# Causal attention in an exact-split kernel: the mask of the row maxima split between VectorE and TensorE

## The chip, the cores and the metric

One core of one Trainium2 chip runs the whole program. The metric is the device time in microseconds (us), as the median of several runs of the same kernel.

## The reference, cut to what matters

The program is a two-layer block on x of 1024 rows by 512: attention, a gated feed-forward, an autocorrelation layer and a second gated feed-forward, each with a layer norm before and after. Only the attention is touched here: 32 query heads of 16 columns, 8 groups of 4 heads that share one key and value head, and a causal mask.

```python
scores = jnp.einsum('bhqd,bhkd->bhqk', q, k)
causal = jnp.triu(jnp.ones((t, t), dtype=bool), 1)
scores = jnp.where(causal[None, None], -jnp.inf, scores)
weights = jax.nn.softmax(scores * (1.0 / HD ** 0.5), axis=-1)
ctx = jnp.einsum('bhqk,bhkd->bhqd', weights, v)
return jnp.dot(ctx, Wo) + bo
```

## The kernel before

Queries and keys are each split into three bfloat16 pieces. Six products of pieces are stacked into 96 rows of contraction (`QROWS`), so that one matmul gives a score that is as good as one in float32.

The softmax needs the maximum of each row before it needs the weights. So the scores are made twice. The first time (`scores`, L1574 and after) they stand with the queries on the partitions, and VectorE takes the maximum over the keys (`row_max`, L1457 and after). The maxima are split in three bfloat16 pieces, transposed by a DMA, and put as three more rows under the queries. The second time (`scores_t`, L1600 and after) they stand with the keys on the partitions; the three rows subtract the maximum, ScalarE takes the exponential (L1565), GpSimd clears the upper triangle of the diagonal block (L1448), and TensorE forms the weighted sums with V (`weighted`, L1630).

**Units.** The row maxima are cut into units, each one bank of 512 float32 scores and one reduction of VectorE. A tile of 128 queries `qt` has, by `row_units`: for the keys in front of the last 512, one unit per head (512 wide, no mask, called whole below); for the rest, whose width is w = 128, 256, 384 or 512, as many heads in one bank as fit. So a row of w = 384 or 512 is alone in its bank (tiles 2, 3, 6, 7), and rows of 128 or 256 are packed by four or by two (tiles 0, 1, 4, 5). A group has 38 units: 16 whole, 16 alone with the diagonal, 6 packed.

**Mask.** Where a row has the diagonal in it, a second matmul adds the mask to its last 128 columns (L1597): the stationary operand is an identity `ident16`, the moving one a `strip` of 128 columns that holds -1e30 above the diagonal. This is done 32 times per group, for the 16 rows alone and for 16 packed ones.

**Banks.** Outside of a first stretch, the units take turns in two banks of PSUM: the matmul of unit u waits until VectorE has taken unit u - 2 (`s_taken`, L1591). In the first stretch (group 0 and six tiles of group 1, ahead of the loop over groups) there are four banks.

**Order.** `pe_group` runs over the key tiles kt = 0 to 7 and puts, slot by slot, one score of the first kind (of a later group, query tile 7 - kt) before one of the second kind, and the weighted sums of the key tile before at fixed slots (`SUM_SLOTS`). Step kt = 0 makes the units of tile 7, kt = 1 those of tile 6, kt = 4 of tile 3, kt = 5 of tile 2. TensorE, VectorE and ScalarE each run their list in order. The loop over groups is a hardware loop for groups 1 to 4, where the values of the waits come out of a register; the other groups are written out.

**Other users.** `row_b` is a row of 512 float32 on each partition. It holds the bias `bo`, loaded by SyncE in `sp_early` after group 0 (L396), and later other rows. VectorE needs the bias first after the attention (`after_attention`, L616). `scales0` waits until three loads have come, two of scales and this one.

Of the kernel before, what the change touches and what calls it, by code (L numbers as in the profile page):

```python
# [5 lines left out]
P = 128  # L6
# [10 lines left out]
NEG = -1.0e30  # L17
# [80 lines left out]
def build(nc, x_in, Wq, Wkv, Wo, bo, gate_t, up_t, down_t, gate_s, up_s, down_s,  # L98
          gate_w, up_w, down_w_in, gate_a, gate_b, up_a, up_b, down_a, down_b, dft, power, inverse, out):
    with ExitStack() as ctx:  # L100
# [48 lines left out]
        vcur = room(196, [NT, 32])  # L149
        strip = room(197, [P], BF16)  # L150
        ident16 = room(197.25, [P], BF16)
# [79 lines left out]

        pool_passed, sp_passed = sem("pool_passed"), sem("sp_passed")
        dve_chain, late_chain, pool_chain = sem("dve_chain"), sem("late_chain"), sem("pool_chain")
# [75 lines left out]

        row_b = sb("row_b", [P, D], F32)  # L310
        sc0 = sb("sc0", [P, 4, N0])
        ex0 = sb("ex0", [P, 4, N0])
# [79 lines left out]
        def sp_early(sp):  # L392

            sp.dma_start(sc0[:, 0, :], gate_s.rearrange("(n p) -> p n", p=P), allow_slow_non_contiguous=True).then_inc(rows_loaded, 16)
            sp.dma_start(sc0[:, 1, :], up_s.rearrange("(n p) -> p n", p=P), allow_slow_non_contiguous=True).then_inc(rows_loaded, 16)
            sp.dma_start(row_b[:, :], bo.rearrange("(a d) -> a d", a=1).broadcast_to([P, D])).then_inc(rows_loaded, 16)  # L396

# [346 lines left out]
        def scales0(dve, link):  # L744

            dve.wait_ge(rows_loaded, 48)
            exponent(link, ex0[:, 0, :], sc0[:, 0, :], 2.0 ** -40)
# [644 lines left out]
        def sp_group(sp, g, shape, upper=0, w0=()):  # L1393
# [18 lines left out]
            if shape == G - 2:  # L1412
                sp.wait_ge(st_ready, 32 * (G - 2))
                hidden_load(sp, 2)
                hidden_load(sp, 3)
            if shape == G - 1:
                hidden_store(sp, 2, 6)
                hidden_store(sp, 3, 7)
                hidden_store(sp, 4, 8)
# [21 lines left out]
        def pool_group(pool, g, shape):  # L1441

            for kt in range(NT):
# [10 lines left out]
                if kt == (NORM_STEP if shape < G - 1 else LAST_NORM_STEP) and shape > 0:  # L1454
                    normalise(pool, g - 1)

        def row_max(dve, g, pos, before=None):  # L1457

            qt = row_tile(pos)
            for u, (heads, k0, k1, diagonal) in enumerate(row_units(qt), units_before(pos)):  # L1460
                dve.wait_ge(s_ready, UNITS * g + u + 1)
                h, n, w = heads[0], len(heads), k1 - k0
                to, t = (mx, qt) if k0 == 0 else (mx2, qt - NT // 2)
                if n == 1:
                    nc.vector.reduce_max(to[:, h, t:t + 1], s_bank(g, u)[:, 0:w], mybir.AxisListType.X).then_inc(s_taken, 1)  # L1465
                else:
                    nc.vector.reduce_max(to[:, h:h + n, t:t + 1], s_bank(g, u)[:, 0:n * w].rearrange("p (n w) -> p n w", n=n),  # L1467
                                         mybir.AxisListType.X).then_inc(s_taken, 1)
                if before is not None and u < units_before(pos) + 4:
                    max_piece(dve, before, u - units_before(pos))  # L1470
# [104 lines left out]
        def scores(pe, g, pos, piece, first):  # L1575
# [8 lines left out]
            if i == 0:  # L1584
# [5 lines left out]
                elif not first or u >= 2:  # L1590
# [3 lines left out]
            last = nc.tensor.matmul(to, qt6[0:QROWS, g % RING, heads[i], qt * P:(qt + 1) * P],  # L1594
                                    kt6[0:QROWS, g, k0:k1], start=True, stop=not diagonal)
            if diagonal:
                last = nc.tensor.matmul(to[:, w - P:w], ident16[:, :], strip[:, :], start=False, stop=True)  # L1597
            if i == len(heads) - 1:
# [125 lines left out]
        def _(pool):  # L1724
# [7 lines left out]
            nc.gpsimd.affine_select(out=strip[:, :], in_=strip[:, :], compare_op=ALU.is_ge, fill=NEG,  # L1732
                                    base=0, pattern=[[-1, P]], channel_multiplier=1).then_inc(strip_ready, 1)
            nc.gpsimd.memset(ident16[:, :], 0.0).then_inc(ident_zero, 1)
# [22 lines left out]
        def _(dve):  # L1757
# [21 lines left out]
            lora_pieces(dve, link)  # L1779

            for j in range(1 + ND):
                if j > ND - EARLY_TILES:
# [199 lines left out]
```

## Time and profile before

| | us |
|---|---|
| median of 3 runs | 833.57 |
| lowest and highest | 830.57, 833.69 |
| the profiled execution | 828.82 |
| its span | 826.8 |
| attention stage (early maxima, then the loop over 8 groups) | about 87 to 400 |
| one group in the hardware loop | 35.1 |

The span runs from the first to the last instruction; 2.0 us of the profiled execution lie around it. The attention stage begins with a stretch of maxima alone, and then goes group by group. After about 400 us the feed-forward and the autocorrelation follow, which the diff touches only by where the bias row is loaded.

### The profile page before, as it was taken

The numbers are of one execution on the slowest core, as the hardware profiler recorded it, in microseconds if no ns is written. First come the engines' busy times: TensorE is split into PE (matmuls) and PEld (weight loads), VectorE is DVE, ScalarE is ACT, GpSimd is POOL, SyncE is SP. The second block draws the span as 40 slices with busy tenths as digits, with TensorE's granted clock in tenths as the row PEclk, the third lists the DMA queues.
The fourth block names the chain that finished last, engine by engine and source line by source line (L and its number), as shares of the span: only waits on it lengthen the run. The fifth ranks groups of instructions, "written<-read, shape, count | busy, mean of one in ns | idle before, by whom it ended". The sixth has DMA issues, their size and how long they took to land.

```text
span 826.8 us, 15372 instructions
## 1 busy us (share of the span) xinstructions
PE 722.7 (87%) x5381; PEld 431.0 (52%) x5402; DVE 621.6 (75%) x1307; ACT 352.0 (43%) x684; POOL 283.0 (34%) x335
## 2 busy tenths in 40 slices
PE   0897789999999999988799997899989999799994
PEld 0563233443434434323356665567667767677772
DVE  6725997777677686977599999986797896878703
ACT  0232216656566565765024345345443533533321
POOL 4034331121213212133125562657435334343331
PEclk9999869999999999989999999999999999999998
DMA  8699976845546443446342486613581111121100
GB/s 208 198 222 286 275 183 142 158 102 118 135 95 124 110 87 74 140 135 191 90 101 55 96 200 145 164 27 105 95 166 27 27 40 27 27 52 20 34 27 25
DMA packets 141540, 93.66 MB, mean 113 GB/s; under 512 B 112444, under 2 KB 119484, under 8 KB 141168
## 3 DMA queue, kind: packets, MB, share of 16 engines
q1 hardware_dynamic: 135032, 76.09, 39.7%
q10 hardware_dynamic: 6208, 11.28, 4.4%
q0 software_dynamic: 240, 5.51, 3.3%
q8 instruction: 36, 0.59, 0.3%
q14 instruction: 24, 0.20, 0.1%
HBM read 48.73 MB, written 29.04 MB: 94 GB/s over the span
## 4 chain that ended last, share of the span: by engine, by line
PE 62%; DVE 11%; ACT 7%; DMA 6%; POOL 6%; issue 5%; SPq 3%; ACTq 0%; POOLq 0%; DVEq 0%
PE ps L1275 20%; PE ps L1297 10%; PE ps L1630 9%; PE ps L1594 7%; PE ps L1607 6%; DVE mx L1465 6%; PE ps L1253 5%; PE ps L1146 3%; DMA qp_d<-arena 2%; ACT arena L1565 2%; POOL arena L1101 2%; POOL arena L1095 2%; DVE mx L1467 1%; DMA arena<-in_L_attn_Wkv_dram 1%; ACT arena L986 1%
## 5 line engine op out<-in xcount | busy, mean ns | idle before, releaser
L1275 PE MATMUL ps<-arena 128*128 128x256 f16 (+1 forms) x1952 | 230.7, 274 | 0.5 <-ACT arena L986 0.5
L1275 PEld LDWEIGHTS ps<-arena 128*128 128x128 f16 (+1 forms) x1952 | 193.0, 100 | 41.1 <-issue 1.7
L1565 ACT ACTIVATE arena<-ps 128x1024 f32<-128x1024 f32 (+7 forms) x256 | 159.6, 651 | 107.0 <-PE ps L1607 103.0
L1465 DVE TENSOR_REDUCE mx<-ps 128x1 f32<-128x512 f32 (+1 forms) x256 | 156.5, 653 | 34.0 <-PE ps L1597 19.4
L1095 POOL TENSOR_TENSOR arena<-arena 128x256 f32<-128x256 f32 (+1 forms) x100 | 83.1, 831 | 221.8 <-ACT arena L986 218.5
L1594 PE MATMUL ps<-arena 96*128 (+4 forms) x384 | 129.6, 351 | 24.4 <-DVE mx L1465 7.9
L1297 PE MATMUL ps<-arena 128*128 128x512 f16 (+2 forms) x467 | 118.8, 383 | 19.9 <-POOL arena L1101 18.3
L1607 PE MATMUL ps<-arena 99*128 (+4 forms) x384 | 122.4, 337 | 8.8 <-ACT arena L1565 7.3
L1448 POOL TENSOR_SCALAR_AFFINE_SELECT arena<-arena 128x512 f32<-128x512 f32 x64 | 41.9, 655 | 210.6 <-ACT arena L1565 210.6
L1594 PEld LDWEIGHTS ps<-arena 96*128 96x128 bf16 (+1 forms) x384 | 38.2, 100 | 110.2 <-issue 48.1
L1630 PE MATMUL ps<-arena 128*32 128x256 f32 (+1 forms) x1280 | 82.6, 366 | 4.7 <-POOL arena L1448 4.2
L1101 POOL TENSOR_TENSOR arena<-arena 128x256 f16<-128x256 f32 (+1 forms) x100 | 82.9, 830 | 0.0
L1297 PEld LDWEIGHTS ps<-arena 128*128 128x128 f16 (+1 forms) x488 | 45.8, 98 | 60.6 <-POOL arena L1101 23.8
L985 ACT ACTIVATE arena<-ps,gs 128x256 f32<-128x256 f32 (+1 forms) x44 | 20.9, 474 | 112.1 <-PE ps L1275 112.1
L985 ACT ACTIVATE arena<-ps,sc 128x256 f32<-128x256 f32 x56 | 26.6, 475 | 88.6 <-PE ps L1275 88.5
L1607 PEld LDWEIGHTS ps<-arena 99*128 (+1 forms) x384 | 36.5, 99 | 49.7 <-ACT arena L1565 18.7
L1597 PE MATMUL ps<-arena 128*128 128x128 bf16 x256 | 56.9, 229 | 0.0
L1467 DVE TENSOR_REDUCE mx<-ps 128x2 f32<-128x512 f32 (+1 forms) x48 | 32.8, 690 | 30.3 <-PE ps L1597 30.0
L1058 POOL TENSOR_TENSOR arena<-arena 128x512 f32<-128x512 f32 (+1 forms) x22 | 29.1, 1332 | 72.2 <-ACT arena L937 72.1
L1253 PE MATMUL ps<-arena 128*128 128x256 f16 (+1 forms) x384 | 46.4, 279 | 6.9 <-POOL arena L1077 5.7
L1630 PEld LDWEIGHTS ps<-arena 128*32 128x32 f32 x1280 | 31.8, 109 | 36.6 <-issue 14.8
L1253 PEld LDWEIGHTS ps<-arena 128*128 128x128 f16 x384 | 37.9, 100 | 16.6 <-POOL arena L1077 6.5
(163 smaller groups left out, 841.2 us busy)
## 6 DMA issues: line engine op xcount, KB each, us to landing
arena<-qp_d SPq DMA_DIRECT2D x48, 128.0 KB, 4.8
lora_d<-arena ACTq DMA_DIRECT2D x20, 256.0 KB, 5.9
arena<-lora_d SPq DMA_DIRECT2D x10, 512.0 KB, 5.6
w1n_d<-arena SPq DMA_DIRECT2D x10, 512.0 KB, 3.8
arena<-rec_d SPq DMA_DIRECT2D x28, 128.0 KB, 2.7
qp_d<-arena SPq DMA_DIRECT2D x12, 256.0 KB, 8.0
w1dn_d<-arena SPq DMA_DIRECT2D x4, 704.0 KB
arena<-in_L_ffn_down_w_dram SPq DMA_DIRECT2D x4, 688.0 KB, 4.1
```

The source lines that it names most:

```text
L985: nc.scalar.activation(sg[0:h, b, :], ps[0:h, b, 0:CH], ACT.Silu, scale=gate[0:h, ht:ht + 1]).then_inc(sg_ready, 1)
L1095: nc.gpsimd.tensor_tensor(hs[0:h, b, :], sg[0:h, b, :], u_sb[0:h, b, :], ALU.mult).then_inc(hs_ready, 1)
L1101: nc.gpsimd.tensor_tensor(hid[0:h, 1, b, :], hs[0:h, b, :], hid[0:h, 0, b, :], ALU.subtract).then_inc(hid_ready, 1)
L1253: last = nc.tensor.matmul(to, lhs(w, kt), rhs(r, kt), start=(kt, w, r) == (parts[0], 0, 0), stop=(kt, w, r) == (parts[-1], 1, 0))
L1275: last = nc.tensor.matmul(ps[0:h, b, CH * o:CH * (o + 1)], w(t[0])[:, kt, ht * P:ht * P + h], xt[:, c, t[1], kt, :], start=(kt, t) == (0, ...
L1297: last = nc.tensor.matmul(ps[:, y_bank(k, i), :], hid[0:h, t[0], b, i * P:(i + 1) * P], down[0:h, ht, :], start=ht == 0 and t == terms[0], ...
L1465: nc.vector.reduce_max(to[:, h, t:t + 1], s_bank(g, u)[:, 0:w], mybir.AxisListType.X).then_inc(s_taken, 1)
L1565: nc.scalar.activation(probs[:, kt % 2, h, kt * P:T], st_bank(h).rearrange("p b n -> p (b n)")[:, kt * P:T], ACT.Exp, scale=HD ** -0.5).th ...
L1594: last = nc.tensor.matmul(to, qt6[0:QROWS, g % RING, heads[i], qt * P:(qt + 1) * P], kt6[0:QROWS, g, k0:k1], start=True, stop=not diagonal)
L1597: last = nc.tensor.matmul(to[:, w - P:w], ident16[:, :], strip[:, :], start=False, stop=True)
L1607: last = nc.tensor.matmul(st_bank(h)[:, b, q0 - b * 512:512], kt6[0:QROWS + MROWS, g, kt * P:(kt + 1) * P], qt6[0:QROWS + MROWS, g % RING, ...
L1630: last = nc.tensor.matmul(o_bank[32 * h:32 * h + 32, b, q0 - b * 512:q1 - b * 512], vcur[:, kt, :], probs[:, kt % 2, h, q0:q1], start=kt = ...
```

## The change

A diagonal row that is alone in its bank gets no mask matmul any more. VectorE takes its maximum with another instruction instead: `tensor_tensor_reduce` adds the strip to the scores on the way and keeps the maximum in an accumulator output. It also writes the sums, which nobody reads, as bfloat16 into `junk`, two halves of `row_b`. The strip grows from 128 to 512 columns, so that the last w columns of it fit a row of width w. Packed rows keep TensorE's product with the last 128 columns of the strip, and VectorE's `reduce_max`. Since both halves of `junk` are written in turn, each new instruction waits until the one two before it is done, and a `sem_inc` ahead of it carries the waits. The bias is loaded into `row_b` only when all maxima are taken.

```diff
-        strip = room(197, [P], BF16)
+        strip = room(79, [D], BF16)
...
+        junk = row_b[:, :].bitcast(BF16).rearrange("p (i n) -> p i n", i=2)
...
+        def first_bias(sp):
+
+            sp.wait_ge(rows_loaded, 32)
+            sp.wait_ge(s_taken, UNITS * G)
             sp.dma_start(row_b[:, :], bo.rearrange("(a d) -> a d", a=1).broadcast_to([P, D])).then_inc(rows_loaded, 16)
...
-            dve.wait_ge(rows_loaded, 48)
+            dve.wait_ge(rows_loaded, 32)
...
             if shape == G - 1:
+                first_bias(sp)
                 hidden_store(sp, 2, 6)
...
+        SINGLES = [u for u, (heads, _, _, diagonal) in enumerate(one for pos in range(NT) for one in row_units(row_tile(pos)))
+                   if diagonal and len(heads) == 1]
...
-                if n == 1:
+                if n == 1 and diagonal:
+                    at = SINGLES.index(u)
+                    if at >= 2:
+                        dve.wait_ge(s_taken, UNITS * g + SINGLES[at - 2] + 1)
+                    elif not isinstance(g, int) or g > 0:
+                        dve.wait_ge(s_taken, UNITS * (g - 1) + SINGLES[at - 2] + 1)
+                    dve.sem_inc(dve_passed)
+                    nc.vector.tensor_tensor_reduce(
+                        out=junk[:, at % 2, 0:w], in0=s_bank(g, u)[:, 0:w], in1=strip[:, D - w:D], scale=1.0, scalar=3.0 * NEG,
+                        op0=ALU.add, op1=ALU.max, accum_out=to[:, h, t:t + 1]).then_inc(s_taken, 1)
+                elif n == 1:
...
-                                    kt6[0:QROWS, g, k0:k1], start=True, stop=not diagonal)
-            if diagonal:
-                last = nc.tensor.matmul(to[:, w - P:w], ident16[:, :], strip[:, :], start=False, stop=True)
+                                    kt6[0:QROWS, g, k0:k1], start=True, stop=not diagonal or len(heads) == 1)
+            if diagonal and len(heads) > 1:
+                last = nc.tensor.matmul(to[:, w - P:w], ident16[:, :], strip[:, D - P:D], start=False, stop=True)
...
             nc.gpsimd.affine_select(out=strip[:, :], in_=strip[:, :], compare_op=ALU.is_ge, fill=NEG,
-                                    base=0, pattern=[[-1, P]], channel_multiplier=1).then_inc(strip_ready, 1)
+                                    base=D - P, pattern=[[-1, D]], channel_multiplier=1).then_inc(strip_ready, 1)
...
+            dve.wait_ge(strip_ready, 1)
             for j in range(1 + ND):
```

## Rows read from the trace of the kernel before

**Rows 1.** The page: busy time, and the chain that ended last by engine.

```profile
PE 722.7 (87%) x5381; PEld 431.0 (52%) x5402; DVE 621.6 (75%) x1307; ACT 352.0 (43%) x684; POOL 283.0 (34%) x335
...
PE 62%; DVE 11%; ACT 7%; DMA 6%; POOL 6%; issue 5%; SPq 3%; ACTq 0%; POOLq 0%; DVEq 0%
```

**Rows 2.** Busy time by stretch: before the loop; in the loop. Then granted clock.

```profile
100.00:105.00 5.00, 3.89 (x15) 0.99 (x14) 5.00 (x10) 0.59 (x1) 1.26 (x1) 0.79 1.02 351
...
240.00:260.00 20.00, 18.36 (x188) 8.51 (x184) 13.20 (x24) 10.90 (x22) 5.59 (x7) 1.00 0.46 108
```

**Rows 3.** Chain of work ahead of the loop: start, us, what.

```profile
87.53 2.40 DVE mx L1465 x4
...
117.79 1.81 DVE mx L1467 x3
```

**Rows 4.** Chain of work in one group: by line, then in order of time.

```profile
by line: PE ps L1630 26.0%; PE ps L1594 23.3%; PE ps L1607 14.9%; issue 12.6%; DVE mx L1465 8.9%; ACT arena L1565 6.9%; PE ps L1597 3.9%; ACT arena L1550 1.9%; DVE mx L1467 1.9%; POOL arena L1448 1.7%; PE ps L1130 1.2%; ACTq L1562 0.1%; POO
...
229.41 1.05 ACT arena L1565
...
231.12 0.06 PE ps L1597
...
231.75 0.70 DVE mx L1465
...
234.50 0.02 issue
234.53 0.57 DVE mx L1465
...
251.70 0.57 DVE mx L1465
```

**Rows 5.** Timeline of that group: start, us, engine, what [idle before it].

```profile
227.38 6.32 DVE L1465 TENSOR_REDUCE mx<-ps 128x1 f32<-128x512 f32 x10 [0.25 <-PE ps L1597]
...
229.36 0.10 PEld L1594 LDWEIGHTS ps<-arena 96*128 x1 [0.24 <-DVE mx L1465]
...
229.41 3.99 ACT L1565 ACTIVATE arena<-ps 128x1024 f32<-128x1024 f32 x4
...
236.18 0.17 DVE L1478 COPY mm<-mx 128x16 f32<-128x16 f32 x1
236.26 0.17 DVE L1479 TENSOR_TENSOR mm<-mx 128x16 f32<-128x16 f32 x1
```

**Rows 6.** Groups of instructions, shapes apart: count, busy us, mean ns, idle before.

```profile
L1465 DVE TENSOR_REDUCE mx<-ps 128x1 f32<-128x512 f32 x192 | 125.0, 686 | 18.8 <-PE ps L1594 13.3 <-PE ps L1597 4.7
L1465 DVE TENSOR_REDUCE mx<-ps 128x1 f32<-128x384 f32 x64 | 34.4, 552 | 15.3 <-PE ps L1597 14.6
...
L629 DVE TENSOR_TENSOR arena<-ps,row_b 128x512 f32<-128x512 f32 x16 | 10.9, 682 | 35.6 <-PE ps L1297 35.5
...
L834 DVE MATCH_VALUE_LOAD arena<-arena 128x8 f32 x8 | 0.7, 92 | 0.3
...
L1019 ACT ACTIVATION_READ_ACCUMULATOR etop<-arena,ntop 128x1 f32 x8 | 1.5, 186 | 0.0
```

**Rows 7.** Chain of work, GpSimd released by ScalarE behind a carried wait.

```profile
257.29 0.39 ACT arena L1565
...
257.85 0.63 POOL arena L1448
```

**Rows 8.** SyncE's queue in the last group, the bias row's load and use.

```profile
377.13 0.78 SPq L466 DMA_DIRECT2D arena<-lora_d  x1
383.49 2.44 SPq L1364 DMA_DIRECT2D arena<-arena  x4
...
L396 SPq DMA_DIRECT2D row_b<-in_L_attn_bo_dram x1: 1340/1340/1340, 153.0 to 153.0; - x1
...
L616 DVE TENSOR_TENSOR arena<-ps,row_b x6: 673/682/693, 402.5 to 434.3; 128x512 f32<-128x512 f32 x6
```

**Rows 9.** GpSimd at the start: the instruction after strip and identity.

```profile
9.82 0.70 POOL L1740 DMA_DIRECT2D w0g_d<-in_L_ffn_gate_t_dram  x1 [7.09 <-DMA arena<-in_L_attn_x_dram]
```

More of the change, by code:

```diff
@@ L230, in build @@
         strip_ready = sem("strip_ready")
-        pool_passed, sp_passed = sem("pool_passed"), sem("sp_passed")
+        pool_passed, sp_passed, dve_passed = sem("pool_passed"), sem("sp_passed"), sem("dve_passed")
         dve_chain, late_chain, pool_chain = sem("dve_chain"), sem("late_chain"), sem("pool_chain")
```

## The prediction

> **What bounds the kernel now.** I read the page first. TensorE is busy for 87% of the span and VectorE for 75%; TensorE has 62% of the chain that ended last and VectorE 11% [rows 1]. That speaks for a change that takes work from TensorE and gives it to VectorE. But shares over the span say nothing of the two stages in which the diff works, so I took the stages apart.
>
> Ahead of the loop over groups, the table by stretch shows VectorE busy without a gap, 5.00 of 5.00 us, and TensorE below 80% [rows 2]. The chain of work agrees: from 87.53 us it lies on VectorE's maxima, bank by bank, until 117.79 + 1.81 = 119.6 us [rows 3]. Near 103 us it steps aside to TensorE for a few units, but VectorE is busy then all the same [rows 2], so its list is a chain of its own. This stretch of 32 us is VectorE's alone.
>
> In the loop VectorE is busy for 13.20 of 20 us, TensorE for 18.36 at a granted clock of 1.00 [rows 2]. The chain of one group, 36.6 us of it as shown, is mostly TensorE's: weighted sums 26.0%, scores of the first kind 23.3%, of the second 14.9%; the masks are 3.9%, the maxima alone in a bank 8.9%, the exponentials 6.9% [rows 4]. What the reader is to see is that these shares are not spread evenly. At step kt = 0 (eight units of 512 columns) VectorE runs ten maxima in one piece, 6.32 us from 227.38, ScalarE runs four exponentials in one piece, 3.99 us from 229.41, and TensorE stands waiting for VectorE at 229.36 [rows 5]. There all three are about equally late.
>
> **The masks that go.** 128 of 256 mask matmuls fall away, 16 per group: 24 ahead of the loop (16 of group 0, 8 in the six tiles of group 1), 104 inside it, 6.5 groups' worth. In the chain a mask takes 0.06 us [rows 4], and its share agrees: 3.9% of 36.6 us is 1.43 us, over 24 pieces 0.06. By the order of the units 11 of these 24 follow a row alone in its bank. The gain in a group is thus at most 11 x 0.06 = 0.66 us, 4.3 us over 6.5 groups. Ahead of the loop the gain is nothing, as TensorE waits there for VectorE.
>
> The Trainium skill (TensorE: Matmul & The Clock Gate, Back-to-back issue gap) gives about 81 ns for each pair of weight load and matmul of 128 columns in a stream; this chain shows 0.06 us. By 81 ns the gain would be 0.89 us per group, 5.8 us in all.
>
> **The new instruction on VectorE.** The trace of before has no such instruction. Its body reads 512 scores in PSUM and a second operand; the nearest row is L629's tensor_tensor with 682 ns, against 686 ns of the maximum that it replaces [rows 6]. So I cost the body at nothing more, for 384 columns too. It also has an accumulator output, and to write it may cost a second, small instruction. Bounds: nothing below, if the body writes it as it ends; above, 186 ns, ScalarE's read of its accumulator; between them 92 ns, VectorE's own small forerunner of another operation [rows 6]. What counts in a full queue is the distance from start to start, and two small VectorE instructions without a wait stand 0.08 us apart, 236.18 to 236.26 [rows 5]. I take 0.09 us, and keep 0 and 0.19 for the range.
>
> The Trainium skill (VectorE: DVE Perf Modes, Two Vector instructions with no wait between them) says that an operation which also writes out its accumulator is two instructions, the main one and an accumulator read. No row of before can show this for VectorE; by this rule the lower bound of nothing drops out.
>
> **The waits that come.** Each new instruction stands behind a `sem_inc` that carries two waits, and behind it on VectorE's queue stand all later maxima, for which TensorE's next-but-one unit waits. The second wait, on the new instruction two before, is already met, since that one is one or more units back. But the carried wait puts a step between the release and the start. GpSimd has the same pattern: ScalarE ends at 257.29 + 0.39 = 257.68 and GpSimd starts at 257.85 [rows 7], 0.17 us, against 0.02 us where VectorE's maximum carries its wait itself, at 234.50 [rows 4]. I take 0.1 us more, between no difference and GpSimd's 0.15. In a full queue the sequencer passes the `sem_inc` while the engine works, so there it costs nothing; where TensorE releases VectorE, it is on the path. Bounds: 0 and 0.15.
>
> **Ahead of the loop.** 24 x 0.09 = +2.2 us, all of it on the path (bounds 0 and 24 x 0.19 = +4.6).
>
> **In one group of the loop.** I call the units of kt = 0 and 1 u0 to u15; the odd ones are the rows alone.
> - kt = 0 and 1. Two masks fewer bring u3 to VectorE 0.12 sooner, the carried wait takes 0.10 back: -0.02. In the piece of ten maxima, u3, u5 and u7 each take 0.09 more before u9 can be written: +0.25. ScalarE's piece beside it ended just then (the chain goes through it, 229.41 + 1.05, [rows 4]), so nothing covers this, and it stays up to the maximum of u10 at 231.75 [rows 4]. At 234.53 TensorE releases u13's maximum of 384 columns, whose end u15 waits for [rows 4]: -0.06 for the mask, +0.10 for the wait, +0.09, so +0.38. The mask of u15 makes +0.32.
> - kt = 4 (tile 3). TensorE sets the pace, three masks of its chain go: -0.18.
> - kt = 5 (tile 2). A maximum of 384 columns is in the chain at 251.70 [rows 4]: +0.19, three masks -0.18: +0.01.
> - Other steps have no row alone: 0.
>
> The sum is +0.15 us per group, 6.5 x 0.15 = +1.0 us. With bounds 0 for accumulator and wait it is -0.66 per group, -4.3. With 0.19 for the accumulator and 0.10 for the wait it is: -0.02 + 0.57 = 0.55, then + 0.23 - 0.06 = 0.72, - 0.18, + 0.11, so +0.65 per group, +4.2.
>
> **The bias row.** It leaves SyncE's queue after group 0, where it took 1.34 us, and comes back in the last group ahead of a store. Two loads and stores end there at 377.13 + 0.78 = 377.9 and the next issue, which writes the context, comes at 383.49 [rows 8]: 5.6 us cover it. If the cover were gone, it would cost at most its 1.34 us. VectorE first reads the row at 402.5 [rows 8], over 20 us after. The wait for all maxima has been met since they ended, in the group before. Nothing.
>
> **The strip** is four times as wide, on GpSimd, which then waits 7.09 us for x [rows 9]. Nothing.
>
> **The sum** is +2.2 + 1.0 = +3.2 us. The profiled execution took 828.8 us and would take 832.0. The runs' median is 833.57, 4.8 above it; the same shift gives 836.8. Half a percent is 4.2 us, about what a measurement of this kernel tells from no change, so the forecast is "no change, on its slow side".
>
> **Rivals.**
> - *The accumulator is dear.* If it costs as ScalarE's does, 0.19 us, the sum is +4.6 + 4.2 = +8.8, 842.4 us. For it: a read of the accumulator must wait for the end of the body. Against it: small VectorE instructions follow each other in 0.08 us.
> - *The added semaphore instruction breaks the overlap.* Maxima in a full queue start about 0.60 us apart though each lasts 686 ns [rows 3, 6] (four in 2.40 us). If the next one could only start when the one before is over, with the accumulator at 0.09 and 0.1 of issue, each costs 0.09 + 0.09 + 0.1 = 0.28: 24 x 0.28 = +6.7, and in the loop about +5, so +12, 845.3 us. Against it: the engine's queue is filled ahead of its work everywhere else in the trace.
> - *TensorE's gain stands alone.* If the body writes its accumulator as it ends and the wait hides, the masks' gain is all there is, -4.3 us, 829.3 us, faster. Its place is the 11 masks in the chain of each group; it decides where accumulator plus wait cost below about 0.04 us each. For it: TensorE's 18.36 of 20 us. Against it: VectorE's ten maxima in one piece.
> - *The body is slower than the maximum*, because it also writes 512 values. L629 writes 512 values, in float32, at 682 ns [rows 6]; so I give this no time of its own.
>
> **How the numbers follow.** Chances: the forecast 0.42, the dear accumulator 0.26, the broken overlap 0.12, the gain alone 0.20. Faster by over 0.5%: 0.14, as the gain alone sits right at that bound and some of it falls within. Within 0.5%: 0.39 of the forecast and 0.06 of the gain alone, 0.45. Slower: 0.38 of the two dear cases and 0.03 of the forecast, 0.41. The range takes in the gain alone at 829.3 and the dear accumulator at 842.4 with a little for the broken overlap: 829 to 844.
>
> **What would show it.** In the profile after: 128 records of the new operation, each with a second small one of 60 to 190 ns if I am right on the accumulator. The piece of VectorE's chain from 87.5 us should end about 2.2 us later than 119.6, measured from its start. The distance between two groups in the loop should be 35.1 + 0.15, within 34.5 and 35.8. At kt = 0 VectorE's piece of ten maxima should be longer and TensorE's waits for VectorE too. After 400 us the distances stay. I am wrong if the loop's period falls by 0.5 or more, which would mean that VectorE has more slack at kt = 0 than the chain lets me see, or if the early stretch grows by more than 5 us, which would be a dear accumulator or a broken overlap.

## The result, and the profile after

| | before | after |
|---|---|---|
| median of 4 runs, us | 832.07 | 842.47 |
| lowest and highest | 827.02, 833.69 | 841.00, 843.59 |
| ratio to before, 95% interval | | 1.0121, 1.0094 to 1.0147 |
| span of the profiled execution | 826.8 | 839.1 |

The change makes the kernel slower by 1.2%, and the interval lies wholly above 1. The time lies inside the stated range, but the forecast was "no change", +3.2 us, and some 10 us came. So the sum is wrong, and the question is where the other 7 us come from.

The page of after, to be read against [rows 1]: busy time, and the chain by engine. VectorE has 128 more records, TensorE 107 fewer (128 masks went; some matmul records are missing from a trace).

```profile
PE 731.6 (87%) x5274; PEld 426.2 (51%) x5274; DVE 619.5 (74%) x1435; ACT 351.6 (42%) x684; POOL 282.4 (34%) x335
...
PE 58%; DVE 10%; issue 6%; POOL 5%; ACT 5%; DMA 1%; another core or an unknown queue 0%; DVEq 0%; SPq 0%; ACTq 0%; POOLq 0%
```

Neither TensorE nor VectorE is busier in share; "issue", time in which an engine waits for nothing that the profile shows, has gone from 5% to 6%.

The stretches of [rows 2], after:

```profile
100.00:105.00 5.00, 3.75 (x12) 0.81 (x10) 5.00 (x15) 0.58 (x1) 1.26 (x1) 0.84 1.06 347
240.00:260.00 20.00, 18.52 (x179) 7.87 (x178) 14.22 (x39) 11.26 (x19) 5.37 (x6) 1.00 0.36 89
```

The instructions of [rows 6], after (line, count, busy us, mean ns, idle before). L1485 is L1465 of before, L1481 the new operation.

```profile
L1485 DVE TENSOR_REDUCE mx<-ps 128x1 f32<-128x512 f32 x128 | 85.9, 686 | 13.1 <-PE ps L1614 12.4
...
L1481 DVE CUSTOM_DVE_ANT_0 row_b<-ps,arena 128x512 bf16<-128x512 f32 x64 | 43.2, 690 | 7.2 <-PE ps L1614 3.7 <-DVE mx L1485 2.0
L1481 DVE CUSTOM_DVE_ANT_0 row_b<-ps,arena 128x384 bf16<-128x384 f32 x64 | 34.7, 556 | 15.8 <-PE ps L1614 15.2
...
L1481 DVE DVE_READ_ACCUMULATOR2_ANT mx<- 128x1 f32 x128 | 10.6, 83 | 0.0
```

The body takes 690 and 556 ns where the plain maximum takes 686 and 552 [rows 6]. Each has a second record of 83 ns, with no idle time before it. The releaser "DVE mx L1485, 2.0" is new. The new wait includes a semaphore that VectorE's own maxima raise, so the view names them; the timeline below shows that TensorE is the one who comes last.

VectorE's timeline ahead of the loop shows what the accumulator read costs (start, duration): the next body starts with the read, 0.61 us after the one before, against 0.60 for plain maxima [rows 3].

```profile
92.51 0.68 DVE L1481 CUSTOM_DVE_ANT_0 row_b<-ps,arena 128x512 bf16<-128x512 f32 x1
93.12 0.08 DVE L1481 DVE_READ_ACCUMULATOR2_ANT mx<- 128x1 f32 x1
93.12 0.69 DVE L1481 CUSTOM_DVE_ANT_0 row_b<-ps,arena 128x512 bf16<-128x512 f32 x1
```

The chain of work of after at the end of this stretch and where TensorE first releases a new instruction (start, us, what):

```profile
120.47 1.81 DVE mx L1487 x3
...
124.17 0.61 PE ps L1614
124.78 0.03 issue
124.81 0.05 DVEq L1480
124.86 0.49 issue
125.34 0.69 DVE row_b L1481
```

VectorE's run ends at 122.28; it began at 89.52, so it is 32.76 us long against 32.15 before (87.45 to 119.6): +0.6. But from the end of TensorE's matmul, 124.78, to the start of VectorE's instruction, 125.34, 0.56 us pass, with the semaphore instruction (DVEq L1480) among them. The step of 0.49 us is an exception; elsewhere it is mostly 0.13, as here in the loop, where 0.20 us pass from release to start:

```profile
238.83 0.03 issue
238.86 0.05 DVEq L1480
238.91 0.13 issue
239.03 0.12 DVE row_b L1481
```

The same in the hardware loop, at kt = 0, to be read against [rows 5]:

```profile
230.66 0.08 DVE mx L1481
230.75 0.60 DVE mx L1485
231.35 0.01 DVEq L1477
231.36 0.05 issue
231.41 0.02 DVEq L1480
231.43 0.13 issue
231.56 0.11 DVE row_b L1481
...
236.17 0.69 DVE mx L1485
236.86 0.13 issue
236.99 0.39 PE ps L1614
```

From 230.66 to 231.56 it is 0.90 us between two starts, where before they stand about 0.63 apart, ten in 6.32 us [rows 5].

TensorE's timeline shows what VectorE waited for: a matmul that ended at 230.89 + 0.39 = 231.28. The register instruction of the wait (L1477; in the hardware loop the value comes out of a register) and the semaphore instruction (L1480) come after that, and VectorE starts 0.28 us after its release.

```profile
230.89 0.39 PE L1614 MATMUL ps<-arena 96*128 x1
```

The timeline of before has the same late release without these steps. The mask ends at 229.59 + 0.22 = 229.81, and the maximum starts at 229.85:

```profile
229.59 0.22 PE L1597 MATMUL ps<-arena 128*128 128x128 bf16 x1
229.85 1.34 DVE L1465 TENSOR_REDUCE mx<-ps 128x1 f32<-128x512 f32 x2
```

By line, "issue" has 18.3% of the chain of that group; before it had 12.6% [rows 4].

GpSimd's first clear of two groups in a row, before and after. The groups are 35.13 us apart before and 35.45 after.

```profile
231.53 0.64 POOL L1448 TENSOR_SCALAR_AFFINE_SELECT arena<-arena 128x512 f32<-128x512 f32 x1 [6.12 <-ACT arena L1565]
266.66 0.64 POOL L1448 TENSOR_SCALAR_AFFINE_SELECT arena<-arena 128x512 f32<-128x512 f32 x1 [6.11 <-ACT arena L1565]
```

```profile
235.51 0.63 POOL L1455 TENSOR_SCALAR_AFFINE_SELECT arena<-arena 128x512 f32<-128x512 f32 x1 [6.05 <-ACT arena L1585]
270.96 0.63 POOL L1455 TENSOR_SCALAR_AFFINE_SELECT arena<-arena 128x512 f32<-128x512 f32 x1 [6.05 <-ACT arena L1585]
```

The bias row, [rows 8]: its issue stands between two others in SyncE's queue at 379.10, and VectorE reads it at 408.0. The strip, [rows 9]: GpSimd still waits 6.41 us for x behind it, until 9.77.

```profile
379.10 0.37 SPq L402 DMA_DIRECT2D row_b<-in_L_attn_bo_dram  x1
...
L622 DVE TENSOR_TENSOR arena<-ps,row_b x6: 673/691/693, 408.0 to 439.0; 128x512 f32<-128x512 f32 x6
```

**Where the 12.3 us between the two spans are.** Up to the last projection pieces (VectorE's subtraction at 86.31 and 88.38) 2.1, in code that the diff hardly touches; in later profiles of both kernels this point lies between 86.1 and 86.9. From there to the first group 40.57 and 41.69: 1.1. The seven distances between groups, 238.5 and 241.5: 3.0. From the last group to the first bias add -0.7. From the first bias add to the last row add of the program 414.7 and 420.7: **6.0**. The end 0.8. So half of the loss lies after 400 us, where both kernels run the same instructions.

There, TensorE waits for a DMA that transposes a tile. The chain of before, and of after:

```profile
725.64 3.17 DMA arena<-arena
...
728.85 2.79 PE ps L1253 x24
```

```profile
733.49 5.20 DMA arena<-arena
...
738.74 4.38 PE ps L1259 x24
```

The DMA takes 5.20 us in place of 3.17, and the 24 matmuls behind it 4.38 in place of 2.79. The granted clock accounts for the second: 1.00 in 729.00 to 731.60 of before, 0.50 in 738.90 to 741.40 of after (the last three figures are clock, DMA share and GB/s), 1.2 GHz in place of 2.4, after TensorE had stood idle for 2.6 us.

```profile
729.00:731.60 2.60, 2.60 (x26) 2.32 (x25) 2.22 (x12) 0.60 (x1) 0.28 (x1) 1.00 0.00 0
```

```profile
738.90:741.40 2.50, 2.50 (x13) 1.74 (x12) 2.39 (x6) 0.00 (x0) 0.00 (x0) 0.50 0.00 0
```

VectorE has a stall in the timeline there that before lacks:

```profile
743.84 0.43 DVE L860 TENSOR_TENSOR arena<-arena 128x256 f32<-128x256 f32 x1 [2.24 <-issue]
```

### The profile page after: what moved, and what is told of

Its sections match the earlier page's. It is cut to its first block, busy times and chain, and to the rows that moved or that the text cites. A ratio compares the mean times of both kernels' runs of the same rounds, so it can differ in the third digit from the quotient of the medians.

```text
span 839.1 us, 15403 instructions
## 1 busy us (share of the span) xinstructions
PE 731.6 (87%) x5274; PEld 426.2 (51%) x5274; DVE 619.5 (74%) x1435; ACT 351.6 (42%) x684; POOL 282.4 (34%) x335
## 4 chain that ended last, share of the span: by engine, by line
PE 58%; DVE 10%; issue 6%; POOL 5%; ACT 5%; DMA 1%; another core or an unknown queue 0%; DVEq 0%; SPq 0%; ACTq 0%; POOLq 0%
PE ps L1281 20%; PE ps L1303 10%; PE ps L1650 9%; PE ps L1614 5%; PE ps L1259 5%; PE ps L1627 5%; DVE mx L1485 4%; PE ps L1152 3%; POOL arena L1107 2%; POOL arena L1101 2%; DVE row_b L1481 2%; ACT arena L1585 2%; DMA arena<-arena 1%; ACT arena L992 1%; POOL arena L1455 1%
## 5 line engine op out<-in xcount | busy, mean ns | idle before, releaser
L1281 PE MATMUL ps<-arena 128*128 128x256 f16 (+1 forms) x1952 | 232.7, 275 | 0.5 <-ACT arena L992 0.5
L1614 PE MATMUL ps<-arena 96*128 (+4 forms) x384 | 132.7, 365 | 30.7 <-DVE mx L1481 7.4
L1303 PE MATMUL ps<-arena 128*128 128x512 f16 (+2 forms) x488 | 123.0, 382 | 17.8 <-POOL arena L1107 17.4
L1627 PE MATMUL ps<-arena 99*128 (+4 forms) x384 | 124.2, 342 | 7.4 <-ACT arena L1585 5.9
L1485 DVE TENSOR_REDUCE mx<-ps 128x1 f32<-128x512 f32 x128 | 85.9, 686 | 13.1 <-PE ps L1614 12.4
L1481 DVE CUSTOM_DVE_ANT_0 row_b<-ps,arena 128x512 bf16<-128x512 f32 (+1 forms) x128 | 77.8, 623 | 23.0 <-PE ps L1614 18.9
L1259 PE MATMUL ps<-arena 128*128 128x256 f16 (+1 forms) x384 | 47.8, 284 | 8.7 <-POOL arena L1083 5.5
```

Of the source, the lines that this page charges most:

```text
L1259: last = nc.tensor.matmul(to, lhs(w, kt), rhs(r, kt), start=(kt, w, r) == (parts[0], 0, 0), stop=(kt, w, r) == (parts[-1], 1, 0))
L1281: last = nc.tensor.matmul(ps[0:h, b, CH * o:CH * (o + 1)], w(t[0])[:, kt, ht * P:ht * P + h], xt[:, c, t[1], kt, :], start=(kt, t) == (0, ...
L1303: last = nc.tensor.matmul(ps[:, y_bank(k, i), :], hid[0:h, t[0], b, i * P:(i + 1) * P], down[0:h, ht, :], start=ht == 0 and t == terms[0], ...
L1481: nc.vector.tensor_tensor_reduce(out=junk[:, at % 2, 0:w], in0=s_bank(g, u)[:, 0:w], in1=strip[:, D - w:D], scale=1.0, scalar=3.0 * NEG, o ...
L1627: last = nc.tensor.matmul(st_bank(h)[:, b, q0 - b * 512:512], kt6[0:QROWS + MROWS, g, kt * P:(kt + 1) * P], qt6[0:QROWS + MROWS, g % RING, ...
```

## The experiments

Ratios are to the kernel before, with 95% intervals. "Group" is the distance of two groups in the hardware loop, "row adds" the time from the first bias add to the last row add, both from the profile. Before has 35.13 and 414.7 us; after 35.45 and 420.7.

**The change again, and before again.** No edit.

> The changed kernel once more, to see which part of its profile repeats. The first profile is 12.3 us longer in its span than that of before: +2.1 until VectorE's long run of maxima begins (87.5 against 89.5), +0.6 inside that run, +0.5 from there to the first group, +3.3 over the eight groups, and +5.8 after the attention, where the diff changes nothing. Theory W (the carried wait): only the part in the groups is the change's, +3 to +4 us by the distances between groups (35.45 against 35.13 in the hardware loop), and the parts before 87 us and after 400 us come out otherwise in this profile. Theory S (a shift that grows): the +5.8 after the attention comes back too. The timed ratio should be 1.009 to 1.015 as before by S; by W alone it should be nearer to 1.005.

> The changed kernel, a third profile. Theory B: 420 us or more from the first bias add to the last scaled row, with TensorE's wait of 2.3 us or more near 739 us. Theory A: it differs from the 420.7 and 423.8 of the other two by more than 2 us. All theories: 35.4 to 35.5 between groups in the hardware loop.

> The kernel before once more, one profile: how far the time from first to last use of the bias row's place (414.7 us in the first profile) and the wait for the transposing DMA near 728 us (0.58) repeat. Theory A: within 414 to 418 with another set of low-clock stretches. Theory B: 414.7 within 0.5.

After: 1.0105 (1.0073 to 1.0138), group 35.43, row adds 423.8; a single run 837.56 us, 35.46, 419.7. Before, a single run: 829.03 us, 35.13, 414.8. So the larger group and the long row adds come back in every profile, as the second theory had it.

**The wait.** Before with the waits and the semaphore instruction of the change, but its plain maxima.

```diff
+                if n == 1 and diagonal:
+                    at = SINGLES.index(u)
+                    dve.wait_ge(s_taken, ...)
+                    dve.sem_inc(dve_passed)
                 if n == 1:
                     nc.vector.reduce_max(...)
```

> The kernel before, with only the two waits and the semaphore instruction ahead of each plain maximum of a diagonal row alone in its bank; masks stay on TensorE, the maxima stay plain, the bias stays. Theory W: the distance between groups in the loop grows from 35.13 by more than the changed kernel's (which had the masks' gain against it), to 35.7 to 36.2, +4 to +7 us in all. Theory C: it stays within 0.1 us of 35.13, and the time within 0.3% of before.

1.0058 (1.0030 to 1.0087), group 35.82, row adds 416.3: the wait alone costs 0.69 us per group, against 0.10 for each release by TensorE in the sum and nothing in a full queue. VectorE's timeline at kt = 0 has stalls of 0.2 us, where before ran ten maxima in one piece [rows 5]:

```profile
227.22 0.69 DVE L1475 TENSOR_REDUCE mx<-ps 128x1 f32<-128x512 f32 x1
228.12 1.29 DVE L1475 TENSOR_REDUCE mx<-ps 128x1 f32<-128x512 f32 x2 [0.21 <-DVE mx L1475]
229.63 6.55 DVE L1475 TENSOR_REDUCE mx<-ps 128x1 f32<-128x512 f32 x10 [0.22 <-DVE mx L1475]
```

**The new instruction without the second wait.** With two banks, unit u is released only after unit u - 2 was taken, so the second wait says nothing new. Here it is dropped there; in the groups that are written out the new instruction carries its wait itself, in the hardware loop the semaphore instruction stays, with one wait.

```diff
-                    if at >= 2:
-                        dve.wait_ge(s_taken, UNITS * g + SINGLES[at - 2] + 1)
-                    ...
-                    dve.sem_inc(dve_passed)
+                    if isinstance(g, int) and UNITS * g + u < AHEAD_UNITS + 2:
...
+                    elif not isinstance(g, int):
+                        dve.sem_inc(dve_passed)
```

> The changed kernel, but the accumulating maximum doesn't wait for the one two before it where TensorE's units take turns in two banks, since the unit itself could only be written once that one was done. In the groups written out it then carries its own wait and has no semaphore instruction ahead; in the hardware loop the semaphore instruction stays, with one wait instead of two. Theory W: in the groups written out (5 and 6) the distance falls below that of before (33.79 us) by up to 0.6 us, and in the hardware loop from 35.45 to 35.2 or so; in all 1.5 to 3 us faster than the changed kernel. Theory C (the accumulating maximum is dear by itself, not its waits): distances stay at 34.1 and 35.4, time as the changed kernel's.

0.9996 (0.9976 to 1.0016), group 35.23, the written-out group 5 to 6 33.27 against 33.79 before and 34.12 after. The slowdown is gone, but not all of it by the groups: 1.5 to 3 us less than the changed kernel were expected, and the medians, 838.89 and 830.24, are 8.7 us apart. The seven distances sum to 238.5 (before 238.5, after 241.5), which gives 3.0 of it, and the row adds are back at 414.9. In the hardware loop, where a semaphore instruction stays, the group is still 0.6 above that of the masks alone, below.

**The masks alone.** Before without the mask product on rows alone, so that their maxima leave out the causal mask.

```diff
-            if diagonal:
+            if diagonal and len(heads) > 1:
                 last = nc.tensor.matmul(to[:, w - P:w], ident16[:, :], strip[:, :], start=False, stop=True)
```

> The kernel before without the mask product on diagonal rows alone in their bank, plain maxima kept. It leaves out the causal mask from the maxima of tiles 2, 3, 6 and 7. It shows what the masks are worth by themselves. By the chain of before: 11 masks of 0.06 us per group, 0.66 us, so 34.5 us between groups and -4.3 us in all. Rival: VectorE's ten maxima in one piece at kt = 0 hold it back, so that only 0.2 to 0.4 us per group come, -1.3 to -2.6 us in all.

1.0003 (0.9986 to 1.0021), group 34.61: -0.5 us per group, against "at most 0.66". The seven distances sum to 235.7, 2.8 us less, where 4.3 us were forecast. The row adds take 416.9, +2.2, and the total does not move: what the groups gain, the later part gives back.

**Strip and late bias alone.** The change with plain maxima and all masks.

> The changed kernel with plain maxima and all masks back on TensorE: what is left of the change is the strip of 512 columns and the bias row that is loaded late. All theories so far: as before, within 0.3%. If the late bias row or the wide strip slow the time after the attention, it is +3 us or more.

1.0004 (0.9991 to 1.0018): nothing, as forecast.

**A late start of the loop.** Before with six chained reductions of VectorE ahead of group 0's late maxima; they compute nothing that is used.

```diff
+            for _ in range(6):
+                link(nc.vector.reduce_max(notdc[:, :], x[:, 0, :], mybir.AxisListType.X))
             for pos in range(EARLY_TILES, NT):
                 row_max(dve, 0, pos)
```

> The kernel before with six chained reductions of one row block on VectorE, whose result nobody reads, put in front of its run of early maxima, where VectorE sets the end: a delay of about 4.8 us (6 x 0.8) and nothing else. It tests what a shift alone does to the feed-forward after the attention, which took 6 to 9 us longer in both profiles of the changed kernel than in before's, though its instructions are the same. Theory A (the rest answers to where it starts: TensorE's waits there meet the clock otherwise): the time from the first bias add (402.5) to the last (817.2), 414.7 us in before, becomes 418 to 424, and the whole +8 to +14 us. Theory B (the changed kernel's own instructions slow the rest): it stays 414 to 416, and the whole is +4 to +5.5 us.

1.0065 (1.0045 to 1.0086); the first group starts 46.0 us after the last pieces, 5.4 later than before, and the row adds take 417.9, +3.2. So VectorE's stretch ahead of the loop is on the path. The row adds lie just below the range of theory A (418 to 424), and the medians are 6.1 us apart (836.19 and 830.11), between the two theories. In this one profile the later part moved, but the 5.2 us transfer did not come: it takes 3.15 here.

**Groups written out.** All groups written out in place of the hardware loop: with the own wait, with before, with the change.

```diff
-            with eng.Fori(1, ND + 1) as g:
-                body(eng, g, 1)
+            for g in range(1, ND + 1):
+                body(eng, g, 1)
```

> The kernel with accumulating maxima that carry their own single wait, and the loop over groups 1 to 4 written out, so that this holds in all groups. Theory W: the distance between groups falls to about 34.6 in groups 1 to 3 and 33.2 in 5, as far as TensorE's masks alone brought it, and the kernel is 2 to 4 us faster than the written-out kernel before; the chain ahead of the first group still costs its 1 to 2 us. Theory C (the accumulating maximum costs in itself): distances at 35.1 and more.

> The kernel before with the loop over groups 1 to 4 written out: the control of the one above. All theories: distances fall a little for the register instructions that go (the written-out groups of before stand 33.8 apart where the looped ones stand 35.1, but one of them has other work in it), the whole -2 to +1 us.

> The changed kernel with the loop over groups 1 to 4 written out: two waits and the semaphore instruction ahead of each accumulating maximum, with constants. Against e7 (own single wait) and e8 (before, written out) it splits the change where no register instruction stands in VectorE's list. Theory W: distance between groups about 34.4, as group 5 of the changed kernel (34.12) stood 0.33 above before's; 0.85 above e7's 33.58; time 5 to 8 us above e7. If the cost of the waits is that of the register instruction for the second value, the distance is at or below e8's 34.12.

| written out | ratio | group | row adds |
|---|---|---|---|
| change with its own wait | 0.9924 (0.9911 to 0.9937), 823.84 us | 33.57 | 414.3 |
| before | 0.9951 (0.9936 to 0.9966), 826.10 us | 34.12 | 414.3 |
| the change | 1.0005 (0.9980 to 1.0029), 831.54 us | 34.44 | 416.4 |

The first beats both kernels. It is 0.55 us per group under its before, as much as the masks alone gave in the loop, so the new instruction is then nearly free; the two waits with their semaphore instruction cost 0.87 us per group. Writing out before alone gave 4.0 us, where -2 to +1 was expected, and so the first group distance of the own wait, expected at 34.6, came out lower too. The chain of the own wait at kt = 0:

```profile
226.17 0.60 DVE row_b L1484
226.77 0.01 DVE mx L1484
226.78 0.60 DVE mx L1488
```

Body after body starts 0.60 to 0.61 us apart, with 0.01 for the accumulator read.

**The change with a late start.** The edit of the late start, in the changed kernel.

> The changed kernel with the six idle reductions of e6 (about 4.4 us) ahead of the early maxima. The changed kernel lost 3.6 us in both profiles between the bias-scaled rows at about 727 and 763 us, where TensorE waited over 2.3 us for a transposing DMA and then ran at the lower granted clock. Theory A (such losses go with where the rest starts): the loss at that place is gone or smaller, and the time is +0 to +3 us above the changed kernel's. Theory B (the loss belongs to the changed kernel's instructions): it stays, and the time is +4 to +6 us above the changed kernel's.

1.0135 (1.0101 to 1.0168); row adds 419.5, and the long transfer (5.00 us) and the slow matmuls (4.11) are there. So this shift in time neither makes nor cures it.

**A shift of VectorE's list.** Semaphore instructions in the gap ahead of `dve_rest` where VectorE waits for TensorE (for 128, half of them in the gap before).

```diff
+            for _ in range(64):
+                dve.sem_inc(dve_passed)
             dve_rest(dve, late)
```

> The changed kernel with 64 semaphore instructions (about 0.04 us each, 2.6 us in all) in a gap of VectorE's list after the attention, where it waits over 5 us for TensorE. Theory A (position in VectorE's list: a fetch of VectorE's instructions falls on a transposing DMA near 735 us, and TensorE, having waited 2.4 us for it, runs at the lower clock): the wait goes back to about 0.6 us and the row adds to the last one take 414 to 418 us instead of 420 to 424; the ratio to before is 1.006 to 1.008 instead of 1.010 to 1.013. Theory B (something else of the changed kernel, its earlier state or its clock history): 420 to 424 us, and the ratio stays at 1.012.

> The same with 128 semaphore instructions, in two gaps. Theory B expects 420 to 424 too, so only together with the run of 64 does it tell; a third, that any added instructions cure it, expects 414 to 418.

> The kernel before with 32 semaphore instructions in the gap. The change lengthens VectorE's list by 160 if the accumulator read is an instruction of its own in the list, which is 32 more than 128. Theory A then expects the loss here too: the row adds take 418 to 420 us in place of 414.8, time +0.4%, 1.003 to 1.006. Theory B expects 414 to 415.5 and 1.000.

> The kernel before with 80 semaphore instructions, the position if the accumulator read is no instruction of the list. Theory A expects the loss in this one or in the one with 32, not in both: 418 to 420 us, 1.003 to 1.006, or 414 to 415.5 and 1.000. Theory B expects 414 to 415.5 and 1.000 in both.

| | ratio | row adds | transfer | 24 matmuls behind it |
|---|---|---|---|---|
| change + 64 | 1.0061 (1.0037 to 1.0085) | 417.2 | 4.10 | 2.79 |
| change + 128 | 1.0115 (1.0070 to 1.0160) | 417.2 | 4.90 | 4.46 |
| before + 32 | 0.9984 (0.9964 to 1.0004) | 415.0 | 3.14 | 2.79 |
| before + 80 | 0.9997 (0.9973 to 1.0022) | 414.4 | 3.26 | 2.79 |

The chain of the change with 64 more:

```profile
734.62 4.10 DMA arena<-arena
...
738.76 2.79 PE ps L1259 x24
```

and with 128 more:

```profile
732.58 4.90 DMA arena<-arena
...
737.53 4.46 PE ps L1259 x24
```

With 64 idle instructions the low clock behind the transfer goes, VectorE's stall of 2.24 us too, and the excess over before falls from 1.05 and 1.21% to 0.6%, although the kernel does more. The transfer still takes 4.10 us, though, where theory A had it back at before's. With 128 both are back (a stall of 2.01 us), as theory A said. The row adds as a whole were no good gauge: with 64, another 24 matmuls near 715 us took 5.34 us in place of 4.28; with 128 those took 2.83. Between 725 and 763 us of before, the step alone is 3.6 us longer in the changed kernel, 0.9 with 64, 3.4 with 128. The control missed: neither 32 nor 80 brings the loss into the kernel before. So the position in VectorE's list is shown to switch this loss in the changed kernel; that it suffices to make it is not.

**What lies inside the transfer.** Two DMA queues carry instructions: q14, which has 24 packets before and 26 after and grows with VectorE's list, and q8, with 36 in both. The DMA view of just the transfer has one packet of each in after (queue: packets, MB, share of 16 engines),

```profile
q8 instruction: 1, 0.02, 1.5%
q14 instruction: 1, 0.01, 0.4%
```

and one of q8 alone in the change with 64 more:

```profile
q8 instruction: 1, 0.02, 1.6%
```

Before has none. All 18 profiles fall into these three cases:

| instruction packets inside | profiles | transfer | TensorE's wait | clock behind it |
|---|---|---|---|---|
| none | before twice, wait alone, rest alone, late start, before + 32, before + 80, the three written out | 3.14 to 3.26 | 0.6 to 0.7 | 1.00 |
| one of q8 | own wait, masks alone, change + 64 | 4.04 to 4.37 | 1.5 to 1.8 | 1.00 |
| one of q8, one of q14 | the change three times, its late start, change + 128 | 4.90 to 5.20 | 2.3 to 2.6 | down to 0.50 |

With the hardware loop, q8's packet is inside in all eight profiles without the 128 masks and in none of the seven with them. So it goes with the removal of the masks, which makes TensorE's list shorter. What moves q14's packet is the length of VectorE's list, as 64 and 128 show. This also says why the control missed: in before with 32 or 80 more, neither packet falls inside.

## Why the prediction was wrong, step by step

Two steps failed: the price of the carried wait inside the groups, and "after 400 us the distances stay".

**The carried wait.** The prediction had it at 0.10 us where TensorE releases VectorE, and "in a full queue the sequencer passes the `sem_inc` while the engine works, so there it costs nothing". The runs: +0.69 us per group for the wait alone, 0.87 in written-out code, about 0.1 or less for all the rest of the new instruction. One error is the size: 0.20 us from release to start where the engine had 0.02, so 0.18 more, and 0.28 us in all with the register instruction. The larger error is the place. The picture of a full queue was wrong. In the hardware loop the two banks make a round: a maximum's 0.70 us, 0.13 until TensorE starts (236.86 in the chain of after), 0.39 for its matmul, 0.02 to 0.03 back, in all 1.24 us for two units, 0.62 for each. That is the 0.63 us at which the ten maxima follow each other [rows 5]. VectorE's queue is never full there; each maximum is released just in time (229.81 and 229.85 above), and what stands between release and start is paid in every round. In after the new instruction is 0.75 to 0.90 us behind the maximum before it. Written out, TensorE starts 0.05 after its release; the round is 1.16 us, shorter than two maxima at 0.60, and an instruction that carries its own wait then costs nothing.

The Trainium skill (Perfetto Trace Analysis, Sequencer-only Instruction and DVE / Act Engine Instruction) says that a sequencer's own instruction holds up the decoding of the next until its semaphores are met and it has run, while an instruction of the engine waits in a queue and lets the sequencer go on. The trace agrees: 0.20 us from release to start at 238.83 with the semaphore instruction, 0.02 for a maximum with its own wait [rows 4].

**The rival of the broken overlap** was given 0.12. It named the right instruction, but not what it does. It had every new instruction wait until the one before is over, ahead of the loop too. There units are released long before, four banks are in use, and the stride stays 0.61, so the overlap is not broken; in the loop it is TensorE's late release that the instruction delays. The rival's +12 us are near the result by luck: +6.7 ahead of the loop did not come, and it had nothing for the later part.

**The accumulator** was taken at 0.09 us, with bounds 0 and 0.19. It is a second instruction of 83 ns, as forecast, but adds 0.01 from start to start, since the next body starts with it (93.12 in the timeline of after). The term ahead of the loop, +2.2, measured +0.6. The lower bound of nothing was the better value, and the rival of the dear accumulator falls with it. Its argument, that the read must wait for the end of the body, does not hold either: the read starts at 93.12, while the body's row goes on to 93.19.

The Trainium skill (VectorE: DVE Perf Modes, Two Vector instructions with no wait between them) says that there are two instructions. The trace agrees, with 128 records of each, but they are not two slots in time: 0.01 us from start to start.

**The masks' gain**: at most 0.66 us per group forecast, 0.5 measured alone. Right in place. The 0.89 us per group that follow from the 81 ns for a pair in the Trainium skill (TensorE: Matmul & The Clock Gate, Back-to-back issue gap) were not reached. The rival in which this gain stands alone holds per group only where the waits are gone (0.55 us, written out with the own wait).

**The body** (690 and 556 ns), **the bias row** and **the strip**: nothing, right.

**The sum per group**: +0.15 forecast, +0.32 measured (masks -0.5, wait +0.7, new instruction about +0.1). The distances between the groups grew by 3.0 us in place of 1.0; 1.26 of it at the last, from 30.14 to 31.41 us.

**"After 400 us the distances stay"**: wrong, and the largest miss. It was put at nothing because the instructions there are the same. In the three profiles of the changed kernel this part grew by 6.0, 9.1 and 5.0 us. Two places are known.

Near 735 us is the transfer with the low clock behind it, 3.6 us together. Two packets of instructions fall into it. With q8's, which comes with the removal of the masks, it is 0.8 to 1.2 us longer, and with q14's, which comes with VectorE's longer list, 0.5 to 1.2 us more, after which 24 matmuls take 4.1 to 4.5 us in place of 2.79. The list's shift by 64 and by 128 shows this for q14; for q8 it rests on the 18 profiles, in which there is no exception. How one packet holds a transfer up by so much no row shows.

Near 710 us TensorE waits 3.44 us for GpSimd, and the 24 matmuls behind it take 2.83 us at full clock or 4.2 to 4.5, once 5.3, at the lower one. Which of the two it is differs from kernel to kernel: 2.83 in before twice, before with 80 more and written out, the own wait looped and written out, and the change with 128 more; the lower clock in the wait alone (4.32), the masks alone (4.49), the rest alone (4.38), the late start (4.21), before with 32 more (4.49), the change (4.28 to 4.49), its late start (4.42) and written out (4.24). What decides it stays open. These two places also cover what the masks alone gave back, 2.2 us: 0.9 us in the transfer and 1.7 near 710.

**The forecast as a whole.** From the last pieces to 400 us the profile after is 3.4 us longer (1.1 + 3.0 - 0.7), about the 3.2 of the sum, though by other terms, which is luck; with nothing else the kernel would be within half a percent. What made it clearly slower is the later part. Neither sign of being wrong came, since both looked at the stages before 400 us: the period rose by 0.32 and the early stretch by 0.6. Of the runs, the wait alone (+0.6%) has half of the loss. With the second wait gone, and the semaphore instruction too outside of the hardware loop, no loss is left: the groups give back 3.0 us, and the later part, where q14's packet no longer falls into the transfer, 5.8.

## What to carry to other kernels

Don't read a run of close instructions as a full queue: add up the round trip between the two engines and compare it with the stride; if they agree, every step between release and start is on the path. Let the instruction that needs a wait carry it, and drop a wait that another one implies, rather than put a semaphore instruction ahead. And after a change, look at the stages that it does not touch: a longer or shorter list of instructions moves the packets that bring instructions, and here the transfers and the clock there moved the time by more than the change itself did. Only kernels that differ in one thing show what an edit is worth.

## What the runs showed beside that

- The hardware loop costs 1.0 us per group: 35.13 against 34.12 written out, 4.0 us in all, more than the change was about. In it a release by VectorE reaches TensorE in 0.13 us about as often as in 0.05, outside of it mostly in 0.05.
- 64 semaphore instructions that do nothing made the changed kernel faster: a ratio of 1.0061, against 1.0105 and 1.0121 without them and 1.0115 with 128. The intervals of 1.0061 and 1.0105 overlap a little (to 1.0085, from 1.0073).
- A wait of TensorE of 2.3 to 2.6 us near 735 us was followed by matmuls at a granted clock that fell to 0.50 (4.1 to 4.5 us for 24, against 2.79); waits of 0.6 to 1.8 us in the same place were followed by the full clock. But near 710 us a wait of 3.44 us was followed by either, so the wait alone does not tell.
